# A routed expert layer on one core: the crossing from paired tiles to single tiles, in another order

## Chip, core and metric

The kernel runs on one core of one Trainium2 chip. The metric is the device time of one execution in microseconds, median of the runs shown. TensorE multiplies matrices, VectorE and ScalarE work between its results and the on-chip memory, GpSimd issues the gathers and scatters of rows, SyncE the plain transfers.

## The reference

A block of gated cross attention, and behind it a mixture of experts with two shared experts, over 2048 rows of 256:

```python
x = x + tanh(g_xattn[0]) * xattn(layernorm(x), ctx_768, ...)      # 16 heads of 64, context of 64 rows
x = x + tanh(g_ffn[0]) * ffn(layernorm(x), ...)

def ffn(x, router_w, router_b, w1, b1, w2, b2, sw1, sb1, sw2, sb2):
    xf = x.reshape(-1, D)                                          # D = 256
    sh = gelu(einsum('nd,sdh->snh', xf, sw1) + sb1[:, None, :])    # S = 2 shared experts, 512 hidden
    shared_out = (einsum('snh,shd->nd', sh, sw2) + sb2.sum(0)) / S
    topv, topi = top_k(xf @ router_w + router_b, 2)                # 2 of E = 8 experts for each row
    probs = softmax(topv)
    comb = einsum('nke,nk->ne', one_hot(topi, E), probs)
    h = gelu(einsum('nd,edh->enh', xf, w1) + b1[:, None, :])
    y = einsum('enh,ehd->end', h, w2) + b2[:, None, :]
    return shared_out + einsum('ne,end->nd', comb, y)
```

## The kernel before

**Stages.** Attention over 16 tiles of 128 rows comes first. Then the shared experts are computed for six of eight subsets of 256 rows, while VectorE ranks the rows by expert. Then come the routed experts, 39 slots of 128 rows each, and at last the shared experts for the two subsets left over (EARLY = 6 and LAST = 7), whose work fills TensorE while the routed results come back from memory.

**Slots.** The rows of one expert are gathered into tiles. Slots 0 to 5 are single tiles; slots 6 to 29 form 12 pairs (DOUBLES), two tiles of the same expert that share one weight load in the first layer; slots 30 to 38 are single again, and slot 30 is SINGLE1. `routed` (L424) runs `step(s, par)` for singles and `double(d, par, s, j)` for pairs, in the same order on each engine: s is the slot, d the pair, par which of two buffers. Each engine has its own list of instructions and waits for counters that others raise, so the order written in each engine's `step` and `double` is the order on the chip.

**A single tile.** GpSimd gathers 128 rows of 1 KB into `xsl` (L747). TensorE turns them (`turn`, L1478), ScalarE copies the turned columns as a rounded part `xsT_hi` (L1031), VectorE makes the rest `xsT_lo` (L2100). TensorE multiplies with w1 in three products, 6 matmuls of 512 columns (L1570, "first layer"). VectorE copies the result to `hs` (L2132), TensorE transposes it back (L1594), ScalarE adds the bias `b1_cur` (set by VectorE, L2117) and takes the gelu (L1068), and copies a rounded part `hr_hi` (L1074); VectorE makes the rest `hr_lo` (L2106). Twelve matmuls with w2 (`give`, L1489, "second layer") make the tile's result, which ScalarE weights (`output`, L1039, `ysl`) and GpSimd scatters to memory (L754). The second layer of slot s - 2 stands in step s on TensorE, between the turning of slot s + 1 and the transposes of hs.

**A pair** (L1597) has its first layer the other way round (L1609), so that nothing is transposed back; ScalarE does gelu and rounded copy in two halves (`gelus`, `kept`, L1083 and L1096), VectorE the rests (`half_left`, L2166), and TensorE's second layer of the pair before (`give_wide`, L1515) has 24 matmuls, the first 12 of the one half of the hidden rows and the last 12 of the other; the first raise `half_used`, the last `ye_psum`. The second layer of the last pair but one (slots 26 and 27) stands in the last pair, that of the last pair (28 and 29) in step 31.

**Buffers of gathered rows.** `xsl` and `xsl2` hold two tiles each, and pairs use them in turn; `xsl2` lies in the same memory as `hs`, which pairs do not use. Singles use `xsl` alone. `gather(s)` (L731) waits until the rows that it overwrites have been turned (`xt_psum`).

**GpSimd's order** (L777): pair d scatters the tiles of pair d - 1, then gathers those of pair d + 3. At d = 9 the gathers are those of slots 30 and 31, at d = 10 that of slot 32, at d = 11 none; then come gather 33, scatter 28, gather 34, scatter 29, and so on.

**Bias weights.** `bias_weights` (L1951) is eight small VectorE instructions, two of each of four kinds, that make the weights with which TensorE adds the second layer's biases; for the two late subsets VectorE makes them at the end of the last pair but one (L2191). TensorE uses them in `project` of those subsets, behind all single tiles.

**Stored weights.** From step 30 on SyncE brings back the shared experts' low parts, eight transfers of 256 KB (L543), each behind a counter of the routed steps.

Of the kernel before, what the change touches and what calls it, by code (L numbers as in the profile page):

```python
# [16 lines left out]
F32 = mybir.dt.float32  # L17
# [52 lines left out]
def build(nc, x, ctx, g_xattn, g_ffn, g_x, b_x, g_c, b_c, Wq, Wk, Wv, Wo,  # L70
          router_w, router_b, w1, b1, w2, b2, sw1, sb1, sw2, sb2, out):
    st = ExitStack()
    with st:
# [494 lines left out]
        def _(pool):  # L568
# [162 lines left out]
            def gather(s):  # L731
# [8 lines left out]
                elif d == 2:  # L740
                    pool.wait_ge(ht_psum, HS_TURNS)
                elif 1 <= d < DOUBLES:
                    pool.wait_ge(xt_psum, s - 3)
                elif s >= 2:
                    pool.wait_ge(xt_psum, s - 1)
                into, loaded = (xsl3, xsl2_loaded) if d == 0 else (xsl2, xsl2_loaded) if wide(d) else (xsl, xsl_loaded)
# [30 lines left out]
            for d in range(1, DOUBLES):  # L777
                for n in range(2):
                    scatter(tile_of(d - 1) + n)
                for n in range(2):  # L780
                    if d + 3 < DOUBLES:
                        gather(tile_of(d + 3) + n)
                    if d + 3 == DOUBLES:
                        gather(SINGLE1 + n)
                if d + 2 == DOUBLES:
                    gather(SINGLE1 + 2)
            for s in range(SINGLE1 + 1, SLOT_TILES):
                if s + 2 < SLOT_TILES:
                    gather(s + 2)
                scatter(s - 3)  # L790
            for s in range(SLOT_TILES - 3, SLOT_TILES):
                scatter(s)

        @block.scalar
        def _(act):
# [280 lines left out]
            def double(d, par, s, j):  # L1076
# [29 lines left out]
                kept(1)  # L1106
                if d == DOUBLES - 1:
                    turned(SINGLE1 + 1, 1)
                output(s - 2, 0)
# [13 lines left out]
        def _(pe):  # L1123
# [348 lines left out]
            def turn(s, par):  # L1472

                pe.wait_ge(xsl_loaded[par], 16 * (s // 2 + 1) if s < DOUBLE0 else 16 * (s // 2 + 1) - 16 * (DOUBLES // 2))
                if s >= 2:
                    pe.wait_ge(xt_lo, s - 1)
                for k in range(KD):
                    last = nc.tensor.transpose(bank[par][:, k * P:(k + 1) * P], xsl[:, par, k * P:(k + 1) * P], ident[:, :])  # L1478
# [27 lines left out]
            def give_wide(s, n):  # L1506
# [3 lines left out]
                for h in range(2):  # L1510
# [47 lines left out]
            def step(s, par):  # L1558
# [22 lines left out]
                if s == SINGLE1 + 1:  # L1581
                    give_wide(s - 3, 1)
                elif s >= 2 and s != SINGLE1:
# [13 lines left out]
            def double(d, par, s, j):  # L1597
# [22 lines left out]
                elif d == DOUBLES - 1:  # L1620
# [3 lines left out]
                    give_wide(s - 2, 0)  # L1624
# [27 lines left out]
        def _(dve):  # L1652
# [481 lines left out]
            def step(s, par):  # L2134
# [9 lines left out]
                if s >= 1 and s != SINGLE1:  # L2144
                    hidden_left(s - 1, 1 - par)
                if s == DOUBLE0 - 3:
# [13 lines left out]

            def double(d, par, s, j):

                def half_left(h):

                    dve.wait_ge(ht_hi, s + (h + 1))
                    nc.vector.tensor_tensor(hr2_lo[:, 2 * h:2 * h + 2, :], hr2[:, :, :], hr2_hi[:, 2 * h:2 * h + 2, :].bitcast(F32),  # L2166
                                            ALU.subtract).then_inc(ht_lo, 1)
# [88 lines left out]
```

## Time and profile before

| | us |
|---|---|
| median of 3 runs | 396.77 |
| lowest, highest run | 394.27, 401.15 |
| the profiled execution | 397.73 |
| its span on the core | 396.0 |
| TensorE, matmuls in flight | 376.8 (95%) |
| VectorE busy | 279.7 (71%) |
| ScalarE busy | 238.5 (60%) |
| GpSimd busy | 222.8 (56%) |

All times of rows are of that one execution, counted from the start of its span. PE is TensorE's matmuls, PEld its weight loads, DVE VectorE, ACT ScalarE, POOL GpSimd. Matmuls are pipelined: a row's time covers those in flight, and the ends of matmuls are modelled. Of a row in the timeline, the figures are start and duration, "x2" is how many instructions were merged, and in brackets stands how long the engine idled before and what ended the wait; "remote" or "another core or an unknown queue" is a wait whose end the trace ascribes to nothing that it shows. The granted clock of TensorE is nine tenths or more in all 40 slices of the page.

### The profile page before, as it was taken

How to read it: one execution, taken by the hardware profiler on the slowest of the kernel's cores; microseconds unless marked ns; L12 is line 12 of the kernel's file. 1: busy time of each engine (PE TensorE's matmuls, PEld its weight loads, DVE VectorE, ACT ScalarE, POOL GpSimd, SP SyncE). 2: the span in 40 equal slices, each digit the busy share in tenths (PEclk: the TensorE clock that was granted, in tenths of full speed). 3: DMA queues.
4: the chain of work that ended last, by engine and by line, in shares of the span. 5: the costliest groups of instructions: out<-in, count | busy, mean ns of one | idle time of the engine just before them, and what ended most of it. 6: DMA issues, size and time to landing. Idle time of an engine off the chain costs nothing.

```text
span 396.0 us, 8868 instructions
## 1 busy us (share of the span) xinstructions
PE 376.8 (95%) x2805; PEld 351.4 (89%) x2806; DVE 279.7 (71%) x612; ACT 238.5 (60%) x538; POOL 222.8 (56%) x268
## 2 busy tenths in 40 slices
PE   8899999999999999997999999989999998989996
PEld 7788899999999898997989988988888997879996
DVE  5799898889888986697859867444554445255386
ACT  2767464675674465668839657565566665667850
POOL 6567756877877742676761245456566665552200
PEclk9999999999999999999999999999999999999999
DMA  7990000000000394208600122122222223641297
GB/s 224 292 320 4 14 15 28 16 25 26 13 13 14 102 362 162 83 4 221 206 2 2 38 58 77 46 78 73 63 80 80 78 83 100 188 134 51 69 355 255
DMA packets 33855, 40.15 MB, mean 101 GB/s; under 512 B 9690, under 2 KB 26524, under 8 KB 33692
## 3 DMA queue, kind: packets, MB, share of 16 engines
q1 hardware_dynamic: 28976, 29.40, 23.7%
q0 software_dynamic: 4768, 10.28, 8.5%
q8 instruction: 19, 0.31, 0.4%
q14 instruction: 16, 0.13, 0.1%
q10 hardware_dynamic: 76, 0.02, 0.0%
HBM read 27.88 MB, written 11.68 MB: 100 GB/s over the span
## 4 chain that ended last, share of the span: by engine, by line
PE 57%; ACT 11%; issue 9%; DMA 8%; DVE 7%; another core or an unknown queue 3%; POOL 2%; DVEq 1%; SPq 1%; ACTq 0%; POOLq 0%
PE psum L1268 11%; PE psum L1312 10%; PE psum L1375 7%; PE psum L1352 6%; PE psum L1570 6%; DMA y_rows<-ybuf 4%; PE psum L1489 3%; PE psum L1232 3%; DMA xsl<-y_rows,table 2%; ACT early_stage L951 2%; ACT hr L1083 2%; PE psum L1515 2%; DMA wq_sb<-in_L_xattn_Wq 2%; ACT hr_hi L1096 2%
## 5 line engine op out<-in xcount | busy, mean ns | idle before, releaser
L754 POOL DMA_INDIRECT y_tok<-ysl,table x39 | 38.7, 993 | 47.4 <-ACT ysl L1039 40.3
L747 POOL DMA_INDIRECT xsl<-y_rows,table x39 | 41.2, 1055 | 34.8 <-PE psum L1375 10.8
L720 POOL DMA_INDIRECT names<-named,pos x32 | 36.3, 1136 | 19.9 <-ACT early_hT_hi L959 8.7
L673 POOL TENSOR_TENSOR Eb<-Eb,rinv 128x512 f32<-128x512 f32 x32 | 33.5, 1065 | 12.0 <-DVE rinv L1824 12.0
L1083 ACT ACTIVATE hr<-psum,b_cur 128x256 f32<-128x256 f32 x48 | 20.1, 470 | 24.1 <-DVE b_cur L2117 11.1
L916 ACT ACTIVATE yTb<-psum 128x256 f32<-128x256 f32 x16 | 6.2, 384 | 43.0 <-PE psum L1332 43.0
L1609 PE MATMUL psum<-xsT_hi,w_cur 128*128 128x256 f32 x192 | 31.6, 287 | 0.3 <-DVE xsT_lo L2112 0.2
L2166 DVE TENSOR_TENSOR hr_lo<-hr,hr_hi 128x512 fp32r<-128x512 f32 x24 | 16.5, 688 | 21.2 <-ACT hr_hi L1096 19.9
L951 ACT ACTIVATE early_stage<-psum,vec_col 128x256 f32<-128x256 f32 x48 | 19.9, 466 | 17.0 <-PE psum L1352 7.8
L1609 PEld LDWEIGHTS psum<-xsT_hi,w_cur 128*128 128x128 f32 x192 | 26.3, 191 | 1.5 <-issue 1.1
L1375 PE MATMUL psum<-sw_hi,early_hT_hi 128*128 128x256 f32 x96 | 25.1, 294 | 2.3 <-ACT early_hT_hi L959 1.8
L656 POOL TENSOR_TENSOR half_sum<-Eb 128x512 f32<-128x512 f32 x16 | 20.7, 1293 | 11.4 <-ACT Eb L871 11.2
L1375 PE MATMUL psum<-sw_lo,early_hT_hi 128*128 128x256 f32 x96 | 23.9, 282 | 0.0
L2132 DVE COPY hs<-psum 128x512 f32<-128x512 f32 x15 | 10.4, 690 | 19.1 <-PE psum L1570 13.6
L1068 ACT ACTIVATE hr<-psum,b_cur 128x128 f32<-128x128 f32 x60 | 17.1, 368 | 8.8 <-PE psum L1594 5.0
L1515 PE MATMUL psum<-w_hi,hr_hi 128*128 x96 | 20.5, 295 | 1.5 <-ACT ysl L1039 1.3
L1375 PEld LDWEIGHTS psum<-sw_hi,early_hT_hi 128*128 128x128 f32 x96 | 18.3, 190 | 3.9 <-ACT early_hT_hi L959 3.1
L1268 PE MATMUL psum<-A_hi,xn_hi 128*128 128x512 f32 (+1 forms) x64 | 21.5, 416 | 0.3 <-POOL xn_lo L682 0.2
L881 ACT ACTIVATE pt_hi<-psum 128x512 fp32r<-128x512 f32 x32 | 17.6, 596 | 6.7 <-PE psum L1232 6.7
L2112 DVE TENSOR_TENSOR xsT_lo<-psum,xsT_hi 128x512 fp32r<-128x512 f32 x12 | 8.3, 691 | 18.8 <-issue 15.8
L1876 DVE TENSOR_TENSOR early_hT_lo<-early_stage,early_hT_hi 128x512 fp32r<-128x512 f32 x24 | 16.4, 687 | 7.2 <-ACT early_hT_hi L959 7.1
L1039 ACT ACTIVATE ysl<-psum,table 128x256 f32<-128x256 f32 x39 | 16.9, 466 | 7.6 <-PE psum L1489 7.6
(275 smaller groups left out, 1256.1 us busy)
## 6 DMA issues: line engine op xcount, KB each, us to landing
w_raw<-in_L_ffn_w SPq DMA_DIRECT2D x2, 4096.0 KB, 15.1
y_got<-y_tok SPq DMA_DIRECT2D x8, 512.0 KB, 7.6
sw_raw<-in_L_ffn_sw SPq DMA_DIRECT2D x2, 1024.0 KB, 13.1
y_rows<-ybuf SPq DMA_DIRECT2D x16, 128.0 KB, 1.7
sw_lo_kept<-sw_lo SPq DMA_DIRECT2D x1, 2048.0 KB
sw_lo<-sw_lo_kept SPq DMA_DIRECT2D x8, 256.0 KB
xs_all<-in_x SPq DMA_DIRECT2D x3, 512.0 KB, 13.5
out<-xs_all SPq DMA_DIRECT2D x3, 512.0 KB, 3.2
```

Of the source, the lines that this page charges most:

```text
L673: nc.gpsimd.tensor_tensor(Eb[q][:, heads, :], Eb[q][:, heads, :], rinv[:, q, heads].unsqueeze(2).broadcast_to([P, H // 2, CTX]), ALU.mult) ...
L720: nc.gpsimd.indirect_dma_start(names, bass.IndirectOffsetOnAxis(ap=pos[:, k, t:t + 1], axis=0), named[:, k, t, :], None).then_inc(scattere ...
L747: nc.gpsimd.indirect_dma_start(into[:, s % 2, :], None, y_rows, bass.IndirectOffsetOnAxis(ap=table[:, s, 0:1].bitcast(I32), axis=0)).then_ ...
L754: nc.gpsimd.indirect_dma_start(y_tok, bass.IndirectOffsetOnAxis(ap=table[:, s, 1:2].bitcast(I32), axis=0), ysl[:, s % 2, :], None).then_in ...
L951: last = nc.scalar.activation(stage[:, j % 2, u, :], bank[2 + j][:, u * SUB:(u + 1) * SUB], ACT.Gelu, bias=sb1_col[:, 2 * j + u:2 * j + u ...
L1083: last = nc.scalar.activation(hr2[:, m, :], bank[2 + 2 * par + h][:, m * 2 * P:(m + 1) * 2 * P], ACT.Gelu, bias=b1_cur[:, par, 2 * h + m:2 ...
L1268: last = nc.tensor.matmul(bank[2 + 2 * par + g][:, :], x_part[:, par, k, :], a_part[:, at(b), k, g * BANK:(g + 1) * BANK].rearrange("p b n ...
L1312: last = nc.tensor.matmul(bank[1][:, 0:D], p_part[:, c, :], v_part[:, at(b), c, :].rearrange("p b n -> p (b n)"), start=start and n == 0, ...
L1352: last = nc.tensor.matmul(bank[2 + j][:, u * SUB:(u + 1) * SUB], w_part[:, s, k, hc * P:(hc + 1) * P], x_part[:, :, k, :], start=(n == 0), ...
L1375: last = nc.tensor.matmul(bank[acc + t][:, 0:D], h_part[:, m, t * P:(t + 1) * P], w_part[:, m, :], start=start and m == 2 * j and w_part i ...
L1515: last = nc.tensor.matmul(bank[6 + t][:, 0:D], h_part[:, m, t * P:(t + 1) * P], w_part[:, at(e), m, :].rearrange("p e n -> p (e n)"), star ...
L1609: last = nc.tensor.matmul(bank[2 + 2 * par + half][:, (m % 2) * 2 * P:(m % 2 + 1) * 2 * P], w1_cur[:, par, w_part, k, m * P:(m + 1) * P], ...
```

## The change

Five things, all around the crossing from the pairs to the last single tiles:

1. Slot 30's rows are gathered into `xsl2` (the first half), not `xsl`; its turning reads from there, and the waits of the gathers of slots 30, 31 and 32 follow.
2. GpSimd's order: slot 31's gather moves from pair 9 to pair 10, in front of slot 32's. Behind the last pair come gathers 33 and 34, then scatter 28, and from there on each scatter s - 3 is followed by the gather of s + 3 (before: gather s + 2, then scatter s - 3).
3. The second layer of slots 26 and 27 is done in two parts: the first 12 matmuls where all 24 stood, the last 12 in step 30, between the turning of slot 31 and the transposes of slot 30's hs. VectorE's rest of the last pair's second half moves from the pair to step 30 accordingly.
4. ScalarE copies slot 31's turned columns before the last pair's second rounded copy, not behind it.
5. VectorE makes the bias weights of the two late subsets at the end of step 33 (in the code, `SINGLE1 + 3`), not in the last pair but one.

```diff
--- before.py
+++ after.py
@@ -739,11 +739,14 @@
                     pool.wait_ge(ht_psum, 2)
                 elif d == 2:
                     pool.wait_ge(ht_psum, HS_TURNS)
-                elif 1 <= d < DOUBLES:
+                elif 1 <= d < DOUBLES or s == SINGLE1:
                     pool.wait_ge(xt_psum, s - 3)
+                elif SINGLE1 < s < SINGLE1 + 3:
+                    pool.wait_ge(xt_psum, SINGLE1)
                 elif s >= 2:
                     pool.wait_ge(xt_psum, s - 1)
-                into, loaded = (xsl3, xsl2_loaded) if d == 0 else (xsl2, xsl2_loaded) if wide(d) else (xsl, xsl_loaded)
+                second = wide(d) or s == SINGLE1
+                into, loaded = (xsl3, xsl2_loaded) if d == 0 else (xsl2, xsl2_loaded) if second else (xsl, xsl_loaded)
                 nc.gpsimd.indirect_dma_start(into[:, s % 2, :], None, y_rows,
                                              bass.IndirectOffsetOnAxis(ap=table[:, s, 0:1].bitcast(I32), axis=0)
                                              ).then_inc(loaded[s % 2], 16)
@@ -780,14 +783,18 @@
                 for n in range(2):
                     if d + 3 < DOUBLES:
                         gather(tile_of(d + 3) + n)
-                    if d + 3 == DOUBLES:
-                        gather(SINGLE1 + n)
+                if d + 3 == DOUBLES:
+                    gather(SINGLE1)
                 if d + 2 == DOUBLES:
+                    gather(SINGLE1 + 1)
                     gather(SINGLE1 + 2)
-            for s in range(SINGLE1 + 1, SLOT_TILES):
-                if s + 2 < SLOT_TILES:
-                    gather(s + 2)
+            gather(SINGLE1 + 3)
+            gather(SINGLE1 + 4)
+            scatter(SINGLE1 - 2)
+            for s in range(SINGLE1 + 2, SLOT_TILES):
                 scatter(s - 3)
+                if s + 3 < SLOT_TILES:
+                    gather(s + 3)
             for s in range(SLOT_TILES - 3, SLOT_TILES):
                 scatter(s)
 
@@ -1103,9 +1110,9 @@
                     turned_wide(s + 2, 1 - par)
                 kept(0)
                 gelus(1)
-                kept(1)
                 if d == DOUBLES - 1:
                     turned(SINGLE1 + 1, 1)
+                kept(1)
                 output(s - 2, 0)
                 output(s - 1, 1)
 
@@ -1471,11 +1478,17 @@
 
             def turn(s, par):
 
-                pe.wait_ge(xsl_loaded[par], 16 * (s // 2 + 1) if s < DOUBLE0 else 16 * (s // 2 + 1) - 16 * (DOUBLES // 2))
+                rows = xsl2 if s == SINGLE1 else xsl
+                if s == SINGLE1:
+                    pe.wait_ge(xsl2_loaded[0], 16 * (DOUBLES // 2 + 1))
+                elif s < DOUBLE0:
+                    pe.wait_ge(xsl_loaded[par], 16 * (s // 2 + 1))
+                else:
+                    pe.wait_ge(xsl_loaded[par], 16 * ((s + par) // 2 - DOUBLES // 2))
                 if s >= 2:
                     pe.wait_ge(xt_lo, s - 1)
                 for k in range(KD):
-                    last = nc.tensor.transpose(bank[par][:, k * P:(k + 1) * P], xsl[:, par, k * P:(k + 1) * P], ident[:, :])
+                    last = nc.tensor.transpose(bank[par][:, k * P:(k + 1) * P], rows[:, par, k * P:(k + 1) * P], ident[:, :])
                 last.then_inc(xt_psum, 1)
 
             def give(s, par, u):
@@ -1503,11 +1516,11 @@
                                                    rows[:, n, k * P:(k + 1) * P], ident[:, :])
                     last.then_inc(xt_psum, 1)
 
-            def give_wide(s, n):
+            def give_wide(s, n, halves=range(2)):
 
                 e = expert(n)
                 pe.wait_ge(ye_ready, s)
-                for h in range(2):
+                for h in halves:
                     pe.wait_ge(ht_lo, s + (h + 1))
                     for t in range(2):
                         for i, (h_part, w_part) in enumerate(((hr2_hi, w2_s[0]), (hr2_hi, w2_s[1]), (hr2_lo, w2_s[0]))):
@@ -1578,9 +1591,11 @@
                         turn_wide(xsl3, xsl2_loaded, 16, s + 1, 0)
                     else:
                         turn(s + 1, 1 - par)
-                if s == SINGLE1 + 1:
+                if s == SINGLE1:
+                    give_wide(s - 4, 0, range(1, 2))
+                elif s == SINGLE1 + 1:
                     give_wide(s - 3, 1)
-                elif s >= 2 and s != SINGLE1:
+                elif s >= 2:
                     if s == 2:
                         pe.wait_ge(w2_ready, E)
                         pe.wait_ge(acc_free, EARLY * TPS + 2)
@@ -1621,7 +1636,7 @@
                     fetch(SINGLE1, entry(SINGLE1))
                     fetch(1, entry(s))
                     turn(SINGLE1, 0)
-                    give_wide(s - 2, 0)
+                    give_wide(s - 2, 0, range(1))
                 else:
                     fetch(par, s + (SINGLES - DOUBLE0))
                     if par == 1:
@@ -2141,8 +2156,12 @@
                         turned_wide(s + 1, 0)
                     else:
                         turned(s + 1, 1 - par)
-                if s >= 1 and s != SINGLE1:
+                if s == SINGLE1:
+                    half_left(s - 2, 1)
+                elif s >= 1:
                     hidden_left(s - 1, 1 - par)
+                if s == SINGLE1 + 3:
+                    bias_weights(EARLY, LAST)
                 if s == DOUBLE0 - 3:
                     dve.wait_ge(sw_moved, 16)
                     dve.wait_ge(ht_psum, 1)
@@ -2158,13 +2177,13 @@
                 if s + 1 == SLOT_TILES:
                     columns_rest(EARLY, late)
 
+            def half_left(s, h):
+
+                dve.wait_ge(ht_hi, s + (h + 1))
+                nc.vector.tensor_tensor(hr2_lo[:, 2 * h:2 * h + 2, :], hr2[:, :, :], hr2_hi[:, 2 * h:2 * h + 2, :].bitcast(F32),
+                                        ALU.subtract).then_inc(ht_lo, 1)
+
             def double(d, par, s, j):
-
-                def half_left(h):
-
-                    dve.wait_ge(ht_hi, s + (h + 1))
-                    nc.vector.tensor_tensor(hr2_lo[:, 2 * h:2 * h + 2, :], hr2[:, :, :], hr2_hi[:, 2 * h:2 * h + 2, :].bitcast(F32),
-                                            ALU.subtract).then_inc(ht_lo, 1)
 
                 if d == 0:
                     hidden_left(DOUBLE0 - 1, 1)
@@ -2178,17 +2197,16 @@
                     turned(SINGLE1, 0)
                 else:
                     turned_wide(s + 2, 1 - par)
-                half_left(0)
+                half_left(s, 0)
                 if more:
                     dve.wait_ge(h_psum, s + 2)
                     move_weights(par, 0)
                 if d == DOUBLES - 1:
                     bias_and_hidden(SINGLE1, 0)
-                half_left(1)
+                else:
+                    half_left(s, 1)
                 if more:
                     move_weights(par, 1)
-                if d == DOUBLES - 2:
-                    bias_weights(EARLY, LAST)
 
             def late_start():
 
```

## Rows read from the trace of the kernel before

**Rows 1.** The page; then busy us of PE, PEld, DVE, ACT, POOL in 357 to 392.

```profile
span 396.0 us, 8868 instructions
...
PE 376.8 (95%) x2805; PEld 351.4 (89%) x2806; DVE 279.7 (71%) x612; ACT 238.5 (60%) x538; POOL 222.8 (56%) x268
...
357.00:392.00 35.00, 35.00 (x284) 34.38 (x283) 22.56 (x31) 20.76 (x50) 4.79 (x5) 1.00 0.56 182
```

**Rows 2.** Waits of TensorE from 325 to 365 us: in total, times, longest.

```profile
PE psum L1594 <- DVE hs L2132: 1.6, 2, 1.1
...
PE psum L1570 <- DVE xsT_lo L2100: 1.3, 4, 0.4
```

**Rows 3.** Timeline of the crossing: start, us, engine, line, what [idle before].

```profile
326.70 0.30 DVE L1956 CAST comb_s<-comb 128x40 fp32r<-128x40 f32 x2
...
326.98 0.48 PE L1515 MATMUL psum<-w_hi,hr_hi 128*128 x2
...
328.43 0.16 DVE L2117 COPY b_cur<-vec_col 128x4 f32 x1
328.62 0.84 ACT L1083 ACTIVATE hr<-psum,b_cur 128x256 f32<-128x256 f32 x2 [1.83 <-DVE b_cur L2117]
...
330.35 0.73 PE L1570 MATMUL psum<-w_hi,xsT_hi 128*128 x2 [0.26 <-DVE xsT_lo L2100]
...
331.83 0.38 PE L1478 MATMUL psum<-ident,xsl 128*128 128x128 f32 x2
...
332.77 0.66 PE L1594 MATMUL psum<-ident,hs 128*128 128x128 f32 x4 [0.56 <-DVE hs L2132]
...
333.81 0.73 PE L1570 MATMUL psum<-w_hi,xsT_hi 128*128 x2 [0.38 <-DVE xsT_lo L2100]
```

**Rows 4.** Timeline of GpSimd: gathers L747 and scatters L754.

```profile
324.05 1.26 POOL L747 DMA_INDIRECT xsl<-y_rows,table  x1 [0.30 <-issue]
...
326.70 1.00 POOL L754 DMA_INDIRECT y_tok<-ysl,table  x1 [1.39 <-ACT ysl L1039]
...
329.33 0.98 POOL L747 DMA_INDIRECT xsl<-y_rows,table  x1 [0.30 <-issue]
...
333.48 0.98 POOL L754 DMA_INDIRECT y_tok<-ysl,table  x1 [3.18 <-ACT ysl L1039]
...
340.96 0.98 POOL L747 DMA_INDIRECT xsl<-y_rows,table  x1 [0.30 <-issue]
```

**Rows 5.** Chain of work in time: two gathers, from their issue to landing.

```profile
282.38 3.22 DMA xsl<-y_rows,table
...
317.60 2.77 DMA xsl<-y_rows,table
```

**Rows 6.** Timeline: outputs of slots 26, 27, second layer of 28, 29, first of 32.

```profile
332.74 0.83 ACT L1039 ACTIVATE ysl<-psum,table 128x256 f32<-128x256 f32 x2
...
335.44 0.48 PE L1515 MATMUL psum<-w_hi,hr_hi 128*128 x2
...
337.86 0.63 ACT L1074 ACTIVATE hr_hi<-hr 128x512 fp32r<-128x512 f32 x1 [3.25 <-PE psum L1515]
...
339.37 0.72 PE L1570 MATMUL psum<-w_hi,xsT_hi 128*128 x2 [0.37 <-DVE xsT_lo L2100]
```

**Rows 7.** Timeline: slot 34's transposes, slot 33's hs and its transposes, first layer of 36.

```profile
344.43 0.44 PE L1478 MATMUL psum<-ident,xsl 128*128 128x128 f32 x2
...
346.75 0.69 DVE L2132 COPY hs<-psum 128x512 f32<-128x512 f32 x1 [3.56 <-remote]
...
347.49 0.66 PE L1594 MATMUL psum<-ident,hs 128*128 128x128 f32 x4 [1.07 <-DVE hs L2132]
...
355.43 0.72 PE L1570 MATMUL psum<-w_hi,xsT_hi 128*128 x2 [0.30 <-DVE xsT_lo L2100]
```

**Rows 8.** Waits: VectorE from 325 to 365 us, and ScalarE over the span.

```profile
DVE hs L2132 <- PE psum L1570: 9.9, 7, 1.8
...
ACT hr_hi L1096 <- remote: 7.7, 8, 1.9
```

## Prediction

> **What bounds the kernel now.** I read the page's engine line first: TensorE has a matmul in flight for 376.8 of 396.0 us [rows 1]. So the change can give back only what TensorE idles in the stretch that it touches, the crossing from the twelve routed pairs to the last nine single tiles, about 325 to 365 us. The waits of that stretch come second. TensorE waits 1.6 us there for VectorE's copy hs and 1.3 us for xsT_lo [rows 2]: 2.9 us, 0.7% of the span, and about the most that can be won. Third, the timeline of the crossing, to see what each wait hangs on. In the last pair VectorE makes the later bias weights from 326.70 on, and only at 328.43 copies the bias that ScalarE's gelu needs; ScalarE starts at 328.62 after 1.83 us of idling, and xsT_lo of slot 30 comes behind it, so that TensorE's first layer of slot 30 starts at 330.35 [rows 3]. There TensorE idles only 0.26 us, because the 24 second-layer matmuls of slots 26 and 27, from 326.98 on, fill the time [rows 3]. The real holes come after: 0.56 us before the transposes of hs at 332.77, 0.38 us before the first layer of slot 31 at 333.81 [rows 3], and 1.07 us at 347.49 [rows 7]. From 357 to 392 us TensorE is busy all the time [rows 1], so that a shift of its work before that should arrive whole at the end.
>
> **The bias weights go to step 33.** They are eight VectorE instructions, from 326.70 to 328.43 [rows 3]. Without them b_cur comes at 326.70 instead of 328.43, 1.73 us earlier; ScalarE is free then (it ends the outputs of slots 24 and 25 at 326.79), so gelu, turned columns and xsT_lo move with it and slot 30's first layer could start at 330.35 - 1.73 = 328.62 [rows 3]. In step 33 VectorE waits 1.4 us a step for the first layer before hs (9.9 us in 7 waits) [rows 8]; 1.73 us of work there overruns this by 0.3 us. I cost it at nothing: TensorE has 12 second-layer matmuls to do between a first layer and the transposes of hs, some 1.5 us (half of the 3.1 us below), and hs takes 0.69 us [rows 7], so 0.8 us are over. Without that cover it costs 0.3 us. The weights' reader, the bias matmul of the late subsets, comes after all single tiles.
>
> **The second layer in two parts.** The 24 matmuls take 3.1 us, from 326.98 to the hole's start at 330.35 - 0.26 = 330.09 [rows 3]; half is 1.55 us, so the first part ends at 328.53, just as slot 30's columns are ready. Slot 30's first layer starts at 328.62 and hands on after 331.83 - 330.35 = 1.48 us, at 330.10 [rows 3]. The work is the same; the second part now stands behind the transposes of slot 31's rows, where TensorE used to wait for hs.
>
> **Slot 31's rows come later.** This is the step that speaks against the change. Before, GpSimd issues their gather at 324.05, behind slot 30's; after, it stands behind the scatters of slots 24 and 25, which wait for ScalarE's outputs, and takes the place of slot 32's gather at 329.33 [rows 4]. From issue to landing a gather took 2.77 us in one row of the chain and 3.22 us in another [rows 5]. So slot 31's rows land at 332.10 to 332.55, where TensorE wants them at 330.10: a wait of 2.0 to 2.45 us, with the second part queued behind it. I take 2.77: that gather was issued 12 us before this one, the other 47 us before. By the Trainium skill ("DMA: Bandwidth & Descriptors", Anatomy of one DMA) a GpSimd DMA has a fixed cost of about 2.0 us, for the most part the receipt of the write, plus bytes over 436 GB/s. For 128 rows of 1 KB that is an estimate of 2.3 us by that page; the wait would be 1.5 us and the end 0.5 us earlier than by the row. The trace has more than the page in both rows.
>
> The other buffer itself buys nothing: slot 30's gather stands where it stood, and slot 32's no longer has to wait for slot 30's transposes, which were done in time.
>
> From 332.10: transposes to about 332.35, second part 1.55 us to 333.9, transposes of hs 0.43 us to 334.35. Slot 31's first layer wants xsT_lo by then: from the transposes at 331.83 to the layer at 333.81 it was 2.0 us [rows 3], which gives 334.1, so TensorE's own order decides: 334.35 against 333.81, 0.54 us later. With the longer landing it is 1.0 us later, with no wait for rows 1.5 us earlier.
>
> ScalarE now waits for slot 31's transposes before the second kept half, and that half waits for the second part to end at 333.9 and takes 0.63 us, as the like copy at 337.86; the outputs of slots 26 and 27 follow at 334.6 instead of 332.74 [rows 6] and take 0.83 us, to 335.45. TensorE needs them for the second layer of slots 28 and 29, at 335.44 + 0.54 = 335.98 [rows 6]: 0.5 us of cover. The half of that layer that frees ScalarE's copy of slot 30 (337.86), and with it slot 32's first layer (339.37) [rows 6], keep their distances, so slot 32 starts 0.54 us later too, at 339.9. SyncE's transfers of names and stored weights hang on the counters of these steps and shift with them; TensorE wants their result only behind the last single tile.
>
> **Fetches one tile ahead.** GpSimd's order is now scatters 26 and 27, gathers 33 and 34, scatter 28. Scatter 26 follows its output by 333.48 - 332.74 = 0.74 us [rows 4, 6], at 335.4; at 1.3 us apiece (the scatter at 326.70 to the gather at 329.33 is two) gather 33 goes out at 338.0, gather 34 at 339.3 instead of 340.96 [rows 4]. They land at 340.8 to 341.2 and 342.1 to 342.5. Slot 33's are wanted at 339.9 + 1.48 = 341.4, a cover of 0.2 us at worst; slot 34's a step later, at about 344.9. Before, slot 34's gather landed by the same count at 343.7 to 344.2 and its transposes came at 344.43 [rows 7], so that little was waited for; 0 to 0.3 us are won, and I take 0.1. Scatter 28 goes out at 340.6, behind the two gathers; only the output of slot 30, two steps on in the same half of the buffer, waits for it.
>
> **The hole at 347.** VectorE waits 3.56 us and copies slot 33's hs only at 346.75, though the transposes that follow the releasing matmul on TensorE began at 344.43, and TensorE then idles 1.07 us [rows 7]. The trace gives no releaser. The pairs show the same kind of late signal: eight waits of hr_hi, 7.7 us [rows 8]. Nothing in the change takes this away by plan, though fetches are further ahead and the stored weights come back at other moments beside them. Bounds: 0 and 1.07 us won. As no row is nearer to the one than to the other I take the half, 0.5 us.
>
> **The sum.** +0.54 (slot 31's rows) - 0.1 (slot 34's) - 0.5 (late signals) = -0.1 us. The profiled execution took 397.73 us, 396.0 of span and 1.7 around it, and would take 397.6; it lies 1.0 us above the median of the runs, 396.77. So 396.7 us.
>
> **Rivals.** *Faster: slot 31's rows are there.* If they land by 330.1, slot 31's first layer starts at 332.3, 1.5 us earlier; with the holes of 1.07 and 0.3 us [rows 7] filled too the time is 2.9 us less, 393.9. It decides at a gather issued by 327.3; against it, scatter 24 alone goes out at 326.70 and a gather that follows two scatters goes out at 329.33 [rows 4]. For it: only ScalarE coming earlier in the pair before, which nothing changed. Chance 0.12.
>
> *Slower: the outputs of slots 26 and 27 hold TensorE.* They now hang on one line: second part, kept half, outputs, next second layer, with 0.5 us of cover. The signal from second-layer matmuls to the kept half was late by 7.7/8 = 1 us on average where a wait shows [rows 8]. From 0.5 us of lateness on it decides: 0.5 us of stall, on top of 1.0 for the longer landing, and the hole at 347 comes again; nothing is won back: +1.5 us, 398.3. Chance 0.27.
>
> *The change moves waits about and nothing else.* TensorE's hole moves from hs to slot 31's rows, and the end stays: 396.8, inside the forecast's own range. Chance 0.1, beside 0.46 for the forecast (its own range, from the bounds above: 0.54 - 0.3 - 1.07 = -0.8 to +1.0 us, 396.0 to 397.8). The last 0.05 is for what no row shows, such as a fall of the granted clock in a hole of 2 us, twice the 1.07 us [rows 7] and longer than the waits seen here.
>
> **How the numbers follow.** The three runs before span 394.27 to 401.15 around 396.77, more than any case here, so the range takes 393.8 (just past the faster rival) to 399.6 (the slower one, and a median that falls high by 1.3). A run of this kernel can be told from no change from about 2%, 7.9 us, on; TensorE's holes here sum to less than half of that, and the slower rival costs 1.5 us. Faster by over 2%: 0.02, for a shift that no row shows; slower: 0.03, with the clock; within 2%: 0.95.
>
> **What would show it.** In the profile after: the first layer of slot 30 about 1.7 us earlier, behind only 12 second-layer matmuls; the transposes of slot 31 waiting about 2 us for a DMA, the largest hole of the crossing; no wait for hs in step 30; the bias weights on VectorE in step 33 with no TensorE wait behind them; slot 34's transposes without a wait. Wrong would be: no wait at slot 31's transposes (then the faster rival), or a wait of slots 28 and 29's second layer for an output (then the slower one).

## The result, and the profile after

| | before | after |
|---|---|---|
| median of 12 runs each | 396.62 us | 400.96 us |
| lowest, highest | 393.82, 401.15 us | 397.66, 404.40 us |
| ratio, 95% interval | 1 | 1.012 [1.0079, 1.0160] |

The change makes the kernel about 1.2% slower. The forecast of 396.7 us (393.8 to 399.6) is missed by 4.3 us. The ratios leave out, for each kernel, runs over 1.5% above its own fastest, which flatters a kernel with a wide spread; so the medians of all runs stand beside them below.

The profiled execution of the changed kernel is its quickest on record, 396.65 us, so its span says nothing against that of before [rows 1]. The page's busy times are hardly changed either; the line to look at is TensorE's clock, which falls to 8 tenths in two slices of the crossing:

```profile
span 394.8 us, 8870 instructions
...
PE 376.1 (95%) x2805; PEld 353.1 (89%) x2806; DVE 280.7 (71%) x612; ACT 239.1 (61%) x538; POOL 222.9 (56%) x268
...
PEclk9999999999999999999999999999999998899999
```

The crossing has to be read by itself. Slot 30's transposes start at 322.58 us here (326.85 before); up to the last pairs the work ahead of them is the same, and its time varies from run to run by more than the change is worth (322.6 to 331.2 us in four profiles of the changed kernel). From there on, TensorE's timeline of the changed kernel (start, duration, and in brackets the idle time before):

```profile
322.58 0.38 PE L1491 MATMUL psum<-ident,xsl 128*128 128x128 f32 x2
...
324.30 0.73 PE L1583 MATMUL psum<-w_hi,xsT_hi 128*128 x2
...
328.00 0.44 PE L1491 MATMUL psum<-ident,xsl 128*128 128x128 f32 x2 [2.06 <-DMA xsl<-y_rows,table]
...
331.03 1.20 PE L1583 MATMUL psum<-w_hi,xsT_hi 128*128 x2
...
333.38 0.48 PE L1528 MATMUL psum<-w_hi,hr_hi 128*128 x2
...
336.70 0.75 PE L1583 MATMUL psum<-w_hi,xsT_hi 128*128 x2
...
342.24 0.76 PE L1583 MATMUL psum<-w_hi,xsT_hi 128*128 x2 [1.52 <-DVE xsT_lo L2115]
```

This answers to [rows 3] and [rows 7]. Slot 30's first layer is early: 1.72 us behind the transposes, not 3.50. Then comes the hole of 2.06 us for slot 31's rows, and slot 31's first layer at 331.03, whose two matmuls take 1.20 us where slot 32's, at 336.70, take 0.75. Before slot 33's first layer stands a second hole of 1.52 us that was not there before. The windows of TensorE show why 1.20 and 0.75 (us, busy time of PE, PEld, DVE, ACT, POOL with instruction counts, then the granted clock):

```profile
326.00:328.00 2.00, 0.00 (x0) 0.00 (x0) 0.69 (x1) 0.83 (x2) 0.96 (x1) 1.00 0.29 84
...
329.20:332.70 3.50, 3.50 (x15) 3.21 (x15) 0.93 (x3) 1.97 (x6) 0.81 (x1) 0.51 0.31 96
332.70:340.00 7.30, 7.30 (x53) 6.60 (x52) 2.51 (x5) 2.73 (x9) 4.17 (x6) 1.00 0.47 153
...
342.90:346.30 3.40, 3.40 (x14) 2.92 (x13) 1.42 (x3) 2.06 (x6) 1.04 (x2) 0.50 0.52 183
```

TensorE did nothing from 325.94 to 328.00, and from 329.23 to 332.64 its granted clock was 1.2 GHz, not 2.4. The same follows the second hole, from 342.89 to 346.30. Each of these stretches lasted 3.41 us at half the clock, so with TensorE full it costs 1.7 us of work (an estimate from these rows). In the kernel before, the window from 330 to 333.5 and all others of the crossing have a clock of 1.00.

GpSimd's timeline answers to [rows 4]: slot 31's gather goes out at 324.89, behind two scatters, 2.31 us behind slot 30's transposes, and its rows release TensorE at 328.00, 3.11 us later. Gathers 33 and 34 stand at 334.48 and 335.76, ahead of scatter 28:

```profile
324.89 0.98 POOL L750 DMA_INDIRECT xsl<-y_rows,table  x1 [0.30 <-issue]
...
334.48 0.98 POOL L750 DMA_INDIRECT xsl<-y_rows,table  x1 [0.30 <-issue]
335.76 0.97 POOL L750 DMA_INDIRECT xsl<-y_rows,table  x1 [0.30 <-issue]
337.04 0.99 POOL L757 DMA_INDIRECT y_tok<-ysl,table  x1 [0.30 <-ACT ysl L1046]
```

What leads to the second hole is seen on ScalarE and VectorE. TensorE ends the second layer of slots 28 and 29 at about 336.5 and slot 32's first layer at 338.4; ScalarE's output of slot 29 and VectorE's hs of slot 32 both start only at 339.2 to 339.3. The output does not wait for a scatter: the counter `ye_psum`, which TensorE raises, steps for slot 29 at 339.16 in the trace:

```profile
339.19 0.48 ACT L1046 ACTIVATE ysl<-psum,table 128x256 f32<-128x256 f32 x1 [2.47 <-remote]
339.56 1.14 ACT L1075 ACTIVATE hr<-psum,b_cur 128x128 f32<-128x128 f32 x4
340.73 0.63 ACT L1081 ACTIVATE hr_hi<-hr 128x512 fp32r<-128x512 f32 x1
341.26 0.37 ACT L1038 ACTIVATE xsT_hi<-psum 128x256 fp32r<-128x256 f32 x1
...
339.32 0.69 DVE L2147 COPY hs<-psum 128x512 f32<-128x512 f32 x1 [2.08 <-PE psum L1583]
...
341.66 0.42 DVE L2115 TENSOR_TENSOR xsT_lo<-psum,xsT_hi 128x256 fp32r<-128x256 f32 x1 [1.65 <-ACT xsT_hi L1038]
```

ScalarE has its gelu, its rounded copy and slot 33's columns behind that output, in this order, and TensorE gets xsT_lo only at 342.1. This is the "late signal" of the prediction (before: hs of slot 33, held for 3.56 us [rows 7]); it came a slot earlier and held TensorE longer.

**The crossing in four profiles of after and three of before.** Us from slot 30's transposes to its first layer, between the first layers of later slots, and to the end of the span. The last column counts falls of the clock between slot 30's transposes and the first layer of slot 36 (after_look1 and before_look1 have one more each ahead of it, in the pairs):

| | to 30 | 30 to 31 | 31 to 32 | 32 to 34 | 34 to 36 | 36 to end | all | falls of the clock |
|---|---|---|---|---|---|---|---|---|
| before | 3.50 | 3.46 | 5.56 | 8.55 | 7.51 | 40.57 | 69.15 | 0 |
| before_look1 | 4.58 | 3.45 | 5.61 | 8.51 | 7.10 | 40.57 | 69.82 | 0 |
| before_look2 | 3.51 | 3.47 | 5.59 | 8.37 | 7.21 | 40.55 | 68.70 | 0 |
| after | 1.73 | 6.72 | 5.67 | 10.63 | 6.95 | 40.55 | 72.25 | 2 |
| after_again | 3.20 | 6.84 | 5.55 | 10.62 | 6.96 | 40.62 | 73.79 | 2 |
| after_look1 | 1.76 | 5.93 | 5.56 | 12.00 | 6.97 | 40.55 | 72.77 | 1 |
| after_look2 | 1.99 | 5.94 | 5.55 | 9.74 | 6.96 | 40.55 | 70.73 | 0 |
| mean of after less mean of before | -1.69 | +2.90 | 0.00 | +2.27 | -0.31 | 0.00 | +3.16 | |

So the loss sits in two places: 30 to 31, which takes back more than slot 30's lead, and 32 to 34. Five falls in four profiles, at 1.7 us each, would be 2.1 us of the 3.16 on the average; the remaining 1.0 us would then lie in the order of the work. The one profile without a fall is 1.5 us above the mean of before.

### The profile page after: what moved, and what is told of

It reads as the page before. It is cut to its first block, busy times and chain, and to the rows that moved or that the text cites. A ratio compares the mean times of both kernels' runs of the same rounds, so it can differ in the third digit from the quotient of the medians.

```text
span 394.8 us, 8870 instructions
## 1 busy us (share of the span) xinstructions
PE 376.1 (95%) x2805; PEld 353.1 (89%) x2806; DVE 280.7 (71%) x612; ACT 239.1 (61%) x538; POOL 222.9 (56%) x268
## 4 chain that ended last, share of the span: by engine, by line
PE 62%; ACT 10%; issue 10%; DMA 7%; DVE 4%; another core or an unknown queue 3%; POOL 1%; DVEq 1%; SPq 1%; ACTq 0%; POOLq 0%
PE psum L1275 11%; PE psum L1319 10%; PE psum L1382 9%; PE psum L1359 7%; PE psum L1583 5%; PE psum L1502 5%; DMA y_rows<-ybuf 4%; PE psum L1239 3%; ACT hr L1090 2%; ACT hr_hi L1103 2%; DMA wq_sb<-in_L_xattn_Wq 2%; PE psum L1528 2%; PE psum L1220 2%; ACT early_stage L958 2%
## 5 line engine op out<-in xcount | busy, mean ns | idle before, releaser
L750 POOL DMA_INDIRECT xsl<-y_rows,table x39 | 40.3, 1034 | 32.3 <-PE psum L1491 11.0
L720 POOL DMA_INDIRECT names<-named,pos x32 | 37.2, 1163 | 17.5 <-issue 8.2
L1103 ACT ACTIVATE hr_hi<-hr 128x512 fp32r<-128x512 f32 x24 | 15.2, 633 | 12.7 <-PE psum L1528 5.4
L1528 PE MATMUL psum<-w_hi,hr_hi 128*128 x96 | 20.8, 298 | 1.8 <-ACT ysl L1046 1.8
```

The lines of the kernel that those rows point to most:

```text
L720: nc.gpsimd.indirect_dma_start(names, bass.IndirectOffsetOnAxis(ap=pos[:, k, t:t + 1], axis=0), named[:, k, t, :], None).then_inc(scattere ...
L750: nc.gpsimd.indirect_dma_start(into[:, s % 2, :], None, y_rows, bass.IndirectOffsetOnAxis(ap=table[:, s, 0:1].bitcast(I32), axis=0)).then_ ...
L1528: last = nc.tensor.matmul(bank[6 + t][:, 0:D], h_part[:, m, t * P:(t + 1) * P], w_part[:, at(e), m, :].rearrange("p e n -> p (e n)"), star ...
```

## The experiments

Theory: the hole of 2 us ahead of slot 31's transposes costs the time, through what follows it. Rivals: noise between chips; another part of the change; the late gather as a transfer. Falls of the clock in a run without a trace are read from its mean granted clock, which does not tell where in the execution they lie: one stretch of 3.41 us at half lowers the mean over 396 us by 0.0043, so I count 0.998 and more as none, 0.993 to 0.997 as one, 0.992 and less as two (three at 0.986).

| kernel | ratio to before, 95% | median, before's | falls per run | crossing, us |
|---|---|---|---|---|
| before (74 runs; one more, of 600.95 us at a mean clock of 0.56, is left out) | 1 | | 0.23 | 69.15, 69.82, 68.70 |
| after_again | 1.0131 [1.0079, 1.0184] | 400.35, 396.26 | 1.00 (all of after) | 73.79 |
| g31_early | 1.0015 [0.9977, 1.0054] | 396.83, 396.26 | 0.42 | 68.49 |
| fill | 1.0030 [0.9990, 1.0070] | 398.44, 396.26 | 0.50 | 69.59 |
| late31_alone | 1.0015 [0.9985, 1.0045] | 396.50, 396.26 | 0.08 | 68.81 |
| half_first | 0.9985 [0.9939, 1.0030] | 397.84, 397.17 | 0.33 | 71.49 |
| g31_old_tail | 1.0010 [0.9966, 1.0054] | 398.37, 397.17 | 0.17 | 69.20 |
| hole_alone | 1.0023 [0.9984, 1.0063] | 399.57, 397.33 | 1.00 | 69.91 |
| early_half_first | 1.0020 [0.9989, 1.0052] | 397.16, 397.33 | 0.50 | 68.89 |

**after_again: the changed kernel, unchanged.**

> The changed kernel once more, on the chip of the three other runs, for a second trace. Theory A (slot 31's rows come 2 us late, and the hole makes TensorE's clock fall): ratio to the kernel before 1.008 to 1.016; a hole of 1.7 to 2.3 us in front of slot 31's transposes, behind it a stretch of about 3.4 us at 1.2 GHz; from slot 30's transposes to the end 72.2 us as in the first trace, against 69.2 us before. Theory B (a late signal from TensorE at slots 32 to 33 and the hole behind it, 1.5 us in the first trace, is the loss): no fall of the clock or no hole at slot 31, but a hole behind slot 32. Theory C (the loss lies ahead of the crossing, in the pairs or in the instruction lists): from slot 30's transposes to the end 69 us, and the time up to them longer than the 326.9 us of before.

It repeats: 1.0131, with the hole of 2.05 us and a second of 1.50 us, each followed by half the clock. The crossing takes 73.79 us, so the loss is not ahead of it (theory C). The holes of A and of B are both there, so this run does not part these two.

**g31_early: slot 31's gather back in pair 9, the rest of the change kept.**

```diff
                 if d + 3 == DOUBLES:
                     gather(SINGLE1)
+                    gather(SINGLE1 + 1)
                 if d + 2 == DOUBLES:
-                    gather(SINGLE1 + 1)
                     gather(SINGLE1 + 2)
```

> The changed kernel with one part undone: slot 31's gather stands in pair 9 again, behind slot 30's, and all else stays as changed. Theory A: no hole at slot 31's transposes, no fall of the clock there; from slot 30's transposes to the end 69.2 - 1.5 = 67.7 us or less, time 1 to 2.5 us below the kernel before, ratio 0.994 to 0.998. Theory B: the hole behind slot 32 stays and the ratio stays above 1.005. Theory C: the ratio stays at 1.01.

1.0015: one moved gather takes the loss away, and the gain that theory A asked for (0.994 to 0.998) does not come. The crossing takes 68.49 us, not 67.7 or less. TensorE's waits in the crossing no longer name the DMA (us in total, times, longest):

```profile
PE psum L1583 <- DVE xsT_lo L2115: 2.1, 3, 1.1
PE psum L1583 <- issue: 0.3, 1, 0.3
```

Slot 31's first layer comes 6.09 us behind slot 30's transposes, 0.87 earlier than before; slot 34's at 20.66, only 0.41 earlier than the 21.07 of before. So half of what the rest of the change wins is gone within three slots, and no gain can be measured. A hole of 1.08 us stands at slot 34's first layer, behind an output of ScalarE that waited 2.38 us for a scatter to land.

**late31_alone: the kernel before, with only this gather moved to pair 10.**

```diff
                 for n in range(2):
                     if d + 3 < DOUBLES:
                         gather(tile_of(d + 3) + n)
-                    if d + 3 == DOUBLES:
-                        gather(SINGLE1 + n)
+                if d + 3 == DOUBLES:
+                    gather(SINGLE1)
                 if d + 2 == DOUBLES:
+                    gather(SINGLE1 + 1)
                     gather(SINGLE1 + 2)
```

> The kernel before with one part of the change alone: slot 31's gather moves from pair 9 to pair 10, in front of slot 32's. In the kernel before TensorE wants the rows at 331.83, and by the first trace they land at about 332.1: a hole of 0.3 to 0.7 us, too short for a fall of the clock. Theory A: ratio 1.000 to 1.003, since the late rows cost 3 us only where the rest of the change makes TensorE come 1.7 us earlier. If the place of the gather alone is the loss: ratio 1.008 or more. Theory C: 1.000.

1.0015. With the old order TensorE reaches these transposes 5 us behind slot 30's and waits only 0.46 us:

```profile
331.18 0.44 PE L1479 MATMUL psum<-ident,xsl 128*128 128x128 f32 x2 [0.46 <-DMA xsl<-y_rows,table]
```

The late gather alone costs nothing that can be measured. The loss needs the late gather and something of the rest of the change. That this is TensorE's earlier arrival is read from the two waits (0.46 us here, 2.06 us in after) and was not tried by itself.

**fill: the changed kernel, with 16 more transposes of the identity ahead of slot 31's, into the same buffer.** They are extra work that nothing reads.

```diff
+                    if s == SINGLE1:
+                        for _ in range(16):
+                            nc.tensor.transpose(bank[1][:, 0:P], ident[:, :], ident[:, :])
                     ...
                         turn(s + 1, 1 - par)
```

> The changed kernel with 16 more transposes of the identity (some 1.9 us of TensorE's time at 0.12 us apiece, into the bank that slot 31's transposes overwrite) in front of slot 31's transposes, so that TensorE works while it would wait; the rows come as late as in the changed kernel. If the fall of the clock is the larger part of the loss (A1): clock full through the crossing, from slot 30's transposes to the end 72.2 - 1.7 = 70.5 us or, with both falls gone, 69 us; ratio 1.000 to 1.005. If the wait itself, with what stands behind it, is the loss (A2): ratio as the changed kernel, 1.010 or more, with the clock full.

1.0030: useless work in the hole wins most of the loss back by the ratio, and about half of it by the medians of all runs (2.2 us above before are left, of 4.1 in after_again). In its profile no hole is left at slot 31 and the clock is full through the crossing. Slot 31's first layer comes 7.08 us behind slot 30's transposes (6.96 before, 7.50 by the forecast), and the end 0.44 us later than before. The second hole remains, as long as in after, with no fall behind it here:

```profile
345.54 0.72 PE L1583 MATMUL psum<-w_hi,xsT_hi 128*128 x2 [1.50 <-DVE xsT_lo L2118]
```

Half of its 12 runs have a fall, and those are 4 us longer than the others (means 401.1 and 396.8 us).

**half_first: the second part of slots 26 and 27's layer ahead of slot 31's transposes.**

```diff
+                    if s == SINGLE1:
+                        give_wide(s - 4, 0, range(1, 2))
                     ...
                         turn(s + 1, 1 - par)
-                if s == SINGLE1:
-                    give_wide(s - 4, 0, range(1, 2))
-                elif s == SINGLE1 + 1:
+                if s == SINGLE1 + 1:
                     give_wide(s - 3, 1)
-                elif s >= 2:
+                elif s >= 2 and s != SINGLE1:
```

> The changed kernel with the second part of slots 26 and 27's second layer (12 matmuls, 1.55 us) in front of slot 31's transposes instead of behind them; the gather stays late. If the emptiness of TensorE in the 2 us wait is the loss: hole of 0.3 to 0.6 us, no fall of the clock there, slot 31's first layer 6.9 to 7.2 us behind slot 30's transposes as in the kernel before, ratio 0.998 to 1.004. If the late rows cost through what hangs on them on other engines (late outputs, late scatters): ratio 1.008 or more although the hole is gone.

0.9985: the work that was queued behind the wait covers it, and 0.66 us of the hole is left. The second hole of 1.50 us still comes, in this profile with one fall. The profile's crossing takes 71.49 us all the same, within the range of after's: slot 31's first layer comes 8.00 us behind slot 30's transposes, not the 6.9 to 7.2 expected, and slots 32 to 34 take 10.92 us. So the twelve runs say that the loss is gone, and the one profile does not show where.

**g31_old_tail: g31_early, and GpSimd's old order behind the pairs.**

> Two parts undone: slot 31's gather in pair 9, and GpSimd's order behind the pairs as before (gather 33, scatter 28, gather 34, scatter 29). In the run with slot 31's gather alone put back, ScalarE waited 2.4 us for scatter 28 to land and TensorE had a hole of 1.1 us at slot 34's first layer, and most of the 0.9 us won at slot 31 was lost there. Theory D (two gathers in front of scatter 28 hold the outputs): no wait of an output for a scatter, no hole of 1 us at slot 34, from slot 30's transposes to the end 67.5 us, ratio 0.994 to 0.998. Rival: TensorE's late signals make the holes, wherever the scatters stand: 68.5 us and 1.000 to 1.003 again.

1.0010: putting the fetches back wins nothing over g31_early. No output waits for a scatter in its profile any more, but the crossing takes 69.20 us, not the 67.5 of theory D, and slots 32 to 34 still take 9.01 us. The new order behind the pairs is neither the loss nor a gain.

**hole_alone: g31_early, where slot 31's transposes also wait for slot 32's rows.**

```diff
+                if s == SINGLE1 + 1:
+                    pe.wait_ge(xsl_loaded[0], 16 * ((s + 1) // 2 - DOUBLES // 2))
                 if s >= 2:
                     pe.wait_ge(xt_lo, s - 1)
```

> The changed kernel with slot 31's gather back in pair 9 (which gave 1.0015 of the kernel before), and with one added wait: slot 31's transposes also wait for slot 32's rows, whose gather stands where the changed kernel has slot 31's. So slot 31's rows are early again, but the hole of about 2 us ahead of its transposes is back. Theory (the hole itself, with the clock's fall and the late signals behind it, costs the time): a hole of 1.8 to 2.2 us at slot 31's transposes, and the time goes back up to 1.008 to 1.016 of before. Rival (not the hole, but the late gather as a transfer, its place in GpSimd's order and what it meets there): the hole is there and the time stays at 0.998 to 1.005.

The hole is back:

```profile
333.23 0.41 PE L1493 MATMUL psum<-ident,xsl 128*128 128x128 f32 x2 [1.82 <-issue]
```

The falls are back as well, 1.00 a run against 0.42 in g31_early, as many as in after. But the one fall in its profile lies at 298.10 us, in the pairs, behind another hole of 1.95 us; behind the hole at slot 31 the clock stays full:

```profile
298.20:301.40 3.20, 3.20 (x17) 3.20 (x16) 1.29 (x3) 1.95 (x4) 2.29 (x4) 0.50 0.23 82
333.20:345.30 12.10, 11.33 (x78) 9.91 (x78) 3.71 (x8) 5.73 (x16) 5.58 (x6) 1.00 0.43 129
```

The ratio is 1.0023 [0.9984, 1.0063], where the theory asked for 1.008 or more and the rival for 0.998 to 1.005. It came out as the rival said, and the theory fails: a hole at this place is not shown to cost what the late gather costs. The median of all runs is 0.56% above before's (2.2 us), so a part of the loss is not ruled out. What the late gather adds to the hole (slot 32's rows come another 1.28 us later with it) was not tried by itself.

**early_half_first: g31_early and half_first together**, the best order that I could see.

> The changed kernel with slot 31's gather back in pair 9 and the second part of the layer of slots 26 and 27 ahead of slot 31's transposes, so that neither waits for the other. Theory (the hole of 2 us is the loss, and what is left of the change wins at most the 0.9 us that it won at slot 31 without it, partly given back at slots 33 and 34): 0.994 to 1.001 of before. Rival (the rest of the change, the fetches one tile ahead and the bias weights in step 33, costs by itself): 1.002 or more.

1.0020 [0.9989, 1.0052]: no better than before. The theory asked for 0.994 to 1.001 and the rival, that the rest of the change costs by itself, for 1.002 or more; the interval takes in both. No kernel here is shown to be faster than the kernel before.

**Four more profiles: after twice, before twice.**

> The changed kernel, one more look. In its timed runs some have a mean clock of 0.998 or 0.999, so no fall in the crossing, and are not faster than the others. If the clock is the larger part of the loss: a look without a fall goes from slot 30's transposes to the end in about 69.5 us. If the wait is: 71.5 us or more without a fall, 72 to 74 with two.

> The same kernel and the same two readings as the look before: without a fall of the clock 69.5 us from slot 30's transposes to the end if the clock is the larger part, 71.5 us or more if the wait is.

> The kernel before once more, unchanged, for a second profile of its crossing: from slot 30's transposes to the end it took 69.15 us in the first, the changed kernel 70.73 to 73.79 in four profiles. Theory (the changed kernel loses its time in the crossing): 68.5 to 70 us again, no hole over 1.3 us behind slot 30's transposes, granted clock full there. Rival (the crossing of the kernel before varies as much by itself): over 70.7 us, or a hole of 1.5 us or a fall of the clock there.

> The kernel before, unchanged, for a third profile of its crossing. As for the second: by the theory 68.5 to 70 us from slot 30's transposes to the end and no fall of the clock in it; by the rival over 70.7 us, or a hole of 1.5 us or a fall of the clock.

They are the rows of the table of crossings. The hole of 2.05 to 2.08 us is in every profile of after; a fall behind it in two of four. The profile without any fall takes 70.73 us, between the two expectations (69.5 and 71.5), so it leaves open which is the larger part, the clock or the wait. Before never has a fall in the crossing, and its 68.7 to 69.8 us lie below all of after's 70.7 to 73.8.

## Why the prediction was wrong

The sum was +0.54 (slot 31's rows) - 0.1 (slot 34's) - 0.5 (late signals). In the means of the table slot 31's first layer comes 1.2 us later (-1.69 + 2.90), the stretch from slot 32 to slot 34 takes 2.3 us more, and from 34 to 36 0.3 us are won. So both large terms failed, the second by more and in its sign.

- **The bias weights** did what it said: slot 30's first layer 1.77 us earlier in the profile of after (predicted 1.73). In after_again it is only 0.3 us earlier, where TensorE idled 1.03 us for an output of ScalarE. In step 33 they run on VectorE from 346.55 to 348.4 us, and TensorE has no hole behind them:

```profile
346.55 0.36 DVE L1971 CAST comb_s<-comb 128x40 fp32r<-128x40 f32 x2
...
347.65 0.76 DVE L1984 TENSOR_TENSOR bias_w<-comb_t,block_of 128x256 fp32r<-128x256 f32 x2
```

- **Slot 31's rows.** The hole was predicted at 2.0 to 2.45 us and is 2.06; the landing was taken at 2.77 us and is 3.11, between the two rows [rows 5]; GpSimd's issue 0.17 us earlier and TensorE's arrival 0.11 us later make up the difference, so the hole's length came out right in part by luck. By the Trainium skill ("DMA: Bandwidth & Descriptors", Anatomy of one DMA) the estimate was 2.3 us from the fixed cost and the bytes; the trace has 0.8 us more, so the row was the better guide. The end of this step, 0.54 us, was mis-sized: at full clock slot 31's first layer is 0.7 and 1.0 us later than before (after_look1, after_look2), and with the clock at half behind the hole 1.5 us (after). At full clock it is the rows: they came 5.49 and 5.70 us behind slot 30's transposes, where the forecast has 5.25.
- **A fall of the granted clock in a hole of 2 us** was named, with a chance of 0.05 with other things and no price. It is the first step that failed, though how much of the loss it makes is not settled. After has a fall somewhere in 15 of 22 executions, before in 13 of 74. In runs of the kernel before the mean is 396.7 us without a fall (61 runs) and 399.2 with one (9), the delay that goes with it included. A fit over all 180 runs of the nine kernels, with a level for each kernel, gives 1.8 us a fall (95% 1.2 to 2.3), about the 1.7 us worked out from the rows. By it 0.77 more falls a run would be 1.4 us of after's 4 us. By the Trainium skill ("TensorE: Matmul & The Clock Gate", HAM oscillation — how this bites in real kernels) a TensorE that waits for a DMA between short stretches of work is throttled and starts the next stretch slowly, and the loop should do its work before it waits for the DMA. That page's kernel waits longer, and at every step. Here two of four profiles of after show it at slot 31's wait of 2.05 to 2.08 us and two do not, and half_first follows the advice.
- **"The hole at 347 ... I take the half, 0.5 us" won** is the second step that failed, and its sign was wrong: by the table 2.27 us were lost there, with three falls of the clock in four profiles. The stretch from slot 32 to slot 34 took 8.4 to 8.6 us in three profiles of before and 9.7 us in the profile of after that has no fall. The 1.07 us was not a fixed amount that better cover could win: the two other profiles of before show holes of 0.61 and 0.42 us there, and the same time for the stretch. In every kernel built on the change slots 32 to 34 took longer than before (8.9 us in g31_early, 9.0 in g31_old_tail and early_half_first, 9.3 in fill and hole_alone, 10.9 in half_first), so part of what slot 30 won is lost there; late31_alone, with only the gather moved, has 8.4. All of them have the split layer, ScalarE's new order and the bias weights in step 33, and none was run with one of these alone, so which of them does it is not shown. Why the signals come late stays open too.
- **The slower rival** had the right side but the wrong mechanism: the second layer of slots 28 and 29 never waits for the outputs of slots 26 and 27 (it starts at 333.38 us with no idle time ahead of it). Its side remark, that the hole comes again, was true. **The faster rival** fell with the hole of 2.06 us.
- **The uncertainty** was read from the spread of the runs, 394 to 401 us, and the range from the delays alone. Nothing in it had a price for the state in which a wait leaves TensorE.

What is shown: the late gather of slot 31 together with the rest of the change is the loss, and neither by itself (g31_early, late31_alone). In the ratios covering the wait takes at least most of it away (fill, half_first). What is not shown is the way from there to the time: the hole by itself is not enough (hole_alone), and how the loss divides is open. After's seven runs without a fall average 401.0 us, no less than the others, so the clock is not all of it; in the fit 2.5 us (1.2 to 3.7) is left to after without any fall, against 1.5 us in the one profile without one.

## What to carry to other kernels

When work is moved so that TensorE reaches a wait earlier, ask what TensorE can still do ahead of it, and put independent work in front of the waiting instruction, not behind it (0.9985 here, against 1.012). The same late gather was free in one order (1.0015) and cost 1.2% in another, so cost the combination and not the parts. A hole that shows in one profile should be compared with a second one, against the time of its whole stretch, before it is counted as something to win.

## What the runs showed of the hardware

- In the last 130 us of the fourteen profiles TensorE has twenty holes of 1.5 to 2.1 us, and ten falls of the granted clock to 1.2 GHz ahead of its last matmul. Nine of the falls came 0.1 to 1.4 us behind the end of such a hole, the tenth 2.9 us behind one and 1.0 us behind a hole of 1.21 us; the other ten holes were not followed by a fall, among them two of the four at slot 31 in after. So in these profiles a hole of this length was followed by a fall half of the time. Matmul pairs of 0.40 us (L1528, at 323.10) take 0.63 us at the lower clock (329.46).
- TensorE's signals reached ScalarE and VectorE up to 2.7 us behind the matmul that raises them (336.5 to 339.2 in after, 344.5 to 346.7 in before), several at once (counters step together from 339.16 to 339.34 in after), while other signals in the same time were prompt (slot 28's counter steps at 336.21 and its output starts at 336.24). In thirteen of the fourteen profiles at least one copy of hs in the single tiles starts 0.7 to 2.7 us behind the modelled end of the first layer that it reads, at places that differ; the cause was not tried.
